# Layer 1 attention: exponentials laid out with the head innermost, one reduction for the sum over heads

### What is the reference?

```python
def _L1_xattn_ref(query, key, value, Wq_w, Wq_b, Wk_w, Wk_b, Wv_w, Wv_b, Wo_w, Wo_b):
    Q = query @ Wq_w.T + Wq_b
    K = key @ Wk_w.T + Wk_b
    V = value @ Wv_w.T + Wv_b
    ...
    Qh, Kh, Vh = (split_heads(Q), split_heads(K), split_heads(V))
    scale = 1.0 / jnp.sqrt(jnp.float32(HEAD_DIM))
    energy = jnp.einsum('bhqd,bhkd->bhqk', Qh, Kh) * scale
    attn = jax.nn.softmax(energy, axis=1)
    out = jnp.einsum('bhqk,bhkd->bhqd', attn, Vh)
    out = out.transpose(0, 2, 1, 3).reshape(b, -1, D_MODEL)
    return out @ Wo_w.T + Wo_b
...
x = x + jnp.tanh(g_xattn[1]) * _L1_xattn_ref(_layernorm(x, axis=-1), ctx_1024, ctx_1024, ...)
```

### Which lines change?

The exponentials of a chunk are stored as tokens x heads, head innermost, in place of heads x tokens. The sum over heads is one reduction along the innermost axis in place of four additions of halves. The subtraction, the exponentials out of PSUM and the value matmuls address the new layout, with 16 elements (64 bytes) between neighbouring tokens; GpSimd's multiplication runs through it in its order, with the reciprocal repeated 16 times.

```diff
--- before.py
+++ after.py
@@ -154,7 +154,8 @@
         BVO = AR[:, A_BC + 2 * D:A_BC + 3 * D].bitcast(BF16)
         ONE3 = OHX[:, 3, :]
         NEG = ar(A_BC + 3 * D, P)
-        EH = [ar(A_E + 1600 * i, QUAD, QUAD * TQ) for i in range(3)]
+        EH = [ar(A_E + 1600 * i, TQ, H) for i in range(3)]
+        EQ = [e.rearrange("p t (a h) -> p a h t", a=QUAD) for e in EH]
         XN = ar(A_XN, NT, D)
         NSC = ar(A_NS, D)
         ATV = [AT[:, i, :].rearrange("p (k t) -> p k t", k=KD) for i in range(2)]
@@ -415,9 +416,9 @@
             def head_weights(b, par, wait, more):
                 for ch, (k0, kn) in enumerate(KCH):
                     pool.wait_ge(sem("rcp_done1"), 3 * b + ch + 1)
-                    e = EH[ch][0:kn].rearrange("p a (h t) -> p (a h) t", h=QUAD)
-                    r = SMH[0:kn, ch, :].rearrange("p (a t) -> p a t", a=1)
-                    nc.gpsimd.tensor_tensor(e, e, r.to_broadcast([kn, H, TQ]), ALU.mult).then_inc(sem("p_done1"), 1)
+                    e = EH[ch][0:kn]
+                    r = SMH[0:kn, ch, :].unsqueeze(2)
+                    nc.gpsimd.tensor_tensor(e, e, r.to_broadcast([kn, TQ, H]), ALU.mult).then_inc(sem("p_done1"), 1)
                     if ch == 1 and more:
                         blockdiag(1, b + 2, par, wait)
 
@@ -619,9 +620,11 @@
                     if not first:
                         act.wait_ge(sem("pv_done1"), 3 * (b - 1) + ch + 1)
                     act.wait_ge(sem("neg_done1"), 3 * b + ch + 1)
-                    nc.scalar.activation(EH[ch][0:kn, 2:4, :], PS[0:kn, 2:4, 0:N4], ACT.Exp).then_inc(sem("psum_exp1"), 1)
+                    nc.scalar.activation(EQ[ch][0:kn, 2:4], PS[0:kn, 2:4, 0:N4].rearrange("p a (h t) -> p a h t", h=QUAD),
+                                         ACT.Exp).then_inc(sem("psum_exp1"), 1)
                     act.wait_ge(sem("sub_done1"), 6 * b + 2 * ch + 2)
-                    nc.scalar.activation(EH[ch][0:kn, 0:2, :], EH[ch][0:kn, 0:2, :], ACT.Exp).then_inc(sem("exp_done1"), 1)
+                    v = EH[ch][0:kn, :, 0:8]
+                    nc.scalar.activation(v, v, ACT.Exp).then_inc(sem("exp_done1"), 1)
                     if ch == 0 and not last:
                         k_evac(1, b + 1, 1 - par, 0)
                         k_evac(1, b + 1, 1 - par, 1)
@@ -1033,17 +1036,11 @@
             apply(NQ - 1, X)
 
 
-            ch1 = Chain(dve, sem("attn_chain1"))
-
             def head_sum(b, c):
 
                 kn = KCH[c][1]
                 dve.wait_ge(sem("exp_done1"), 3 * b + c + 1)
-                e, s8, s4, s2 = EH[c][0:kn], wk(0, 800)[0:kn], wk(800, 400)[0:kn], wk(1200, 200)[0:kn]
-                ch1(nc.vector.tensor_tensor(s8.rearrange("p (a n) -> p a n", a=2), e[:, 0:2], e[:, 2:4], ALU.add))
-                ch1(nc.vector.tensor_tensor(s4, s8[:, 0:400], s8[:, 400:800], ALU.add))
-                ch1(nc.vector.tensor_tensor(s2, s4[:, 0:200], s4[:, 200:400], ALU.add))
-                nc.vector.tensor_tensor(SMH[0:kn, c, :], s2[:, 0:TQ], s2[:, TQ:2 * TQ], ALU.add).then_inc(
+                nc.vector.tensor_reduce(SMH[0:kn, c, :], EH[c][0:kn], axis=AX.X, op=ALU.add).then_inc(
                     sem("hsum_done1"), 1)
                 dve.wait_ge(sem("hsum_done1"), 3 * b + c + 1)
                 nc.vector.reciprocal(SMH[0:kn, c, :], SMH[0:kn, c, :]).then_inc(sem("rcp_done1"), 1)
@@ -1069,7 +1066,7 @@
                         dve.wait_ge(sem("pv_done1"), 3 * (b - 1) + c + 1)
 
                     for bk in range(2):
-                        ins = nc.vector.tensor_tensor(EH[c][0:kn, bk, :].rearrange("p (h t) -> p h t", h=QUAD), s4[:, bk],
+                        ins = nc.vector.tensor_tensor(EQ[c][0:kn, bk], s4[:, bk],
                                                       MXH[0:kn].unsqueeze(1).to_broadcast([kn, QUAD, TQ]), ALU.subtract)
                         ins.then_inc(sem("sub_done1"), 1)
                     if c or not first:
@@ -1079,11 +1076,8 @@
 
             attn1(0, 0, True, False)
             with dve.Fori(0, (NT - 2) // 2) as r:
-                ch1.begin(18 * r + 6)
                 for h in range(2):
                     attn1(2 * r + h + 1, 1 - h, False, False)
-                assert ch1.n == 18
-            ch1.begin(18 * ((NT - 2) // 2) + 6)
             attn1(NT - 1, 1, False, True)
             head_sum(NT - 1, 2)
             wo_add1(NT - 1, 1)
@@ -1499,9 +1493,8 @@
                 for g in range(8):
                     q, c8 = g % 4, g // 4
                     for j in range(2):
-                        e = (2 * c8 + j) * TQ
                         ins = mm(PS[32 * q:32 * q + 32, 4 + c8, 0:TQ], VP[par][0:kn, c, j, 32 * g:32 * g + 32],
-                                 EH[c][0:kn, q, e:e + TQ],
+                                 EH[c][0:kn, :, 4 * q + 2 * c8 + j],
                                  start=(c == 0 and j == 0), stop=(c == 2 and j == 1), skip_group_check=True)
                 ins.then_inc(sem("pv_done1"), 1)
```

### What does the profiler show before the change?

One profiled execution on the slowest core, in us unless ns is written; L12 is line 12 of the kernel. 1 busy time (PEld: TensorE's weight loads), 2 busy tenths in 40 slices (PEclk: granted clock), 3 DMA queues, 4 the chain that ended last, 5 costly groups with the idle time before them and its releaser, 6 DMA issues.

```text
span 1721.4 us, 27079 instructions
## 1 busy us (share of the span) xinstructions
PE 1455.1 (85%) x9110; PEld 894.5 (52%) x9111; DVE 974.3 (57%) x2085; ACT 603.2 (35%) x1477; POOL 464.6 (27%) x338
## 2 busy tenths in 40 slices
PE   5999999999699389999999678899898344999980
PEld 3566666666466345555555345555555232666650
DVE  3566666666865710000000269999999677555546
ACT  2566666666121022222222133333333102343430
POOL 2000000000100111111111115566566405555540
PEclk9899999999899589999999889999999655999995
DMA  8000000000300700000000350000000230222226
GB/s 281 17 18 17 9 17 17 17 9 1 118 10 20 266 25 24 24 21 24 21 24 21 106 183 19 17 17 26 17 17 0 75 113 16 79 79 78 77 68 190
DMA packets 62534, 93.86 MB, mean 55 GB/s; under 512 B 6689, under 2 KB 43497, under 8 KB 62497
## 3 DMA queue, kind: packets, MB, share of 16 engines
q1 hardware_dynamic: 53184, 67.94, 12.3%
q0 software_dynamic: 9312, 25.44, 4.8%
HBM read 75.72 MB, written 17.63 MB: 54 GB/s over the span
## 4 chain that ended last, share of the span: by engine, by line
PE 69%; DVE 14%; issue 7%; ACT 3%; DMA 2%; POOL 2%; SPq 2%; DVEq 0%; ACTq 0%; POOLq 0%
PE PS L1398 7%; PE PS L1410 7%; PE PS L1559 6%; PE PS L1439 6%; PE PS L1250 6%; PE PS L1240 6%; PE PS L1264 5%; PE PS L1190 4%; DVE head_max L1065 3%; PE PS L1340 3%; PE PS L1488 3%; PE PS L1180 3%; DVE work L1043 2%; PE PS L1331 2%; SPq L192 2%
## 5 line engine op out<-in xcount | busy, mean ns | idle before, releaser
L420 POOL TENSOR_TENSOR arena<-arena,head_sum 121x1600 f32<-121x1600 f32 (+1 forms) x48 | 171.4, 3570 | 147.2 <-DVE head_sum L1049 147.2
L770 DVE TENSOR_REDUCE neg_max<-PS 100x2 f32<-100x722 f32 x128 | 116.1, 908 | 130.6 <-PE PS L1240 130.5
L350 POOL DMA_INDIRECT work<-tokens,token_of_row x97 | 94.2, 971 | 271.0 <-PE PS L1385 258.2
L978 DVE TENSOR_TENSOR work<-work,PS 128x512 f32<-128x512 f32 x32 | 22.0, 687 | 234.5 <-PE PS L1410 234.5
L526 ACT ACTIVATE work<-PS,neg_max 100x361 f32<-100x361 f32 x256 | 140.7, 560 | 2.0 <-DVE neg_max L770 2.0
L341 POOL TENSOR_TENSOR arena<-arena,consts 128x200 f32<-128x200 f32 x64 | 45.9, 737 | 342.1 <-PE PS L1240 335.3
L357 POOL DMA_INDIRECT pairs_y<-work,pair_of_row x97 | 95.8, 987 | 143.9 <-ACT work L579 143.0
L1398 PE MATMUL PS<-arena,work 128*128 x516 | 130.5, 385 | 0.0
L1250 PEld LDWEIGHTS PS<-consts,work 100*121 100x121 f32 x768 | 92.5, 187 | 69.4 <-issue 49.8
L508 ACT ACTIVATE arena<-PS 121x600 f32<-121x600 f32 x128 | 85.9, 671 | 121.0 <-PE PS L1250 121.0
L1559 PE MATMUL PS<-arena,work 128*128 x260 | 124.0, 599 | 0.0
(11 more groups left out here) (203 smaller groups left out, 2522.1 us busy)
## 6 DMA issues: line engine op xcount, KB each, us to landing
arena<-in_L_ffn_w SPq DMA_DIRECT2D x40, 512.0 KB, 8.9
arena<-in_ctx_t SPq DMA_DIRECT2D x32, 361.0 KB, 3.0
arena<-in_L_ffn_wg SPq DMA_DIRECT2D x8, 1024.0 KB, 8.3
arena<-pairs_y SPq DMA_DIRECT2D x8, 800.0 KB
arena<-in_L_ffn_w SPq DMA_DIRECT2D x16, 256.0 KB, 9.1
tokens<-arena SPq DMA_DIRECT2D x8, 400.0 KB
work<-pairs_y SPq DMA_DIRECT2D x16, 200.0 KB
arena<-in_L_xattn_w SPq DMA_DIRECT2D x2, 1024.0 KB, 11.7
```

Of the source, the lines that this page charges most:

```text
L420: nc.gpsimd.tensor_tensor(e, e, r.to_broadcast([kn, H, TQ]), ALU.mult).then_inc(sem("p_done1"), 1)
```

### How long did it take before?

| what | value |
|---|---|
| median of 3 runs | 1726.26 us (1724.44 to 1729.05) |
| profiled execution | 1723.64 us, span 1721.4 us |
| TensorE matmul busy | 1455.1 us, 85% |
| VectorE busy | 974.3 us, 57% |
| ScalarE busy | 603.2 us, 35% |
| GpSimd busy | 464.6 us, 27% |
| layer 1 attention | about 1025 to 1350 us of the span, granted TensorE clock 1.00 |

### What happened to the run time?

Slower: a run takes 2.4% more time than it did.

The changed kernel takes 1767.46 us (median of 4, 1765.55 to 1768.77), the kernel before 1725.35 us beside it: ratio 1.0241, interval 1.022 to 1.0261, 42.1 us slower. The loss lies in the layer 1 attention. From the first maximum over heads to the last the stage took 1343.8 - 1025.9 = 317.9 us before; the row of the same instruction (shortest, median and longest in ns, first and last start in us) after gives 1393.0 - 1025.4 = 367.6 us, 49.7 more.

The account below looks back on a forecast made before the run. The prediction took TensorE's own work to bound the layer 1 attention, with VectorE nearly level. Only TensorE's wait for the maximum would come back: 1726.3 - 11.4 = 1715 us, range 1709 to 1762.

Parts of the forecast that it names:

- full pace is a little likelier: Layer 1 value matmuls: reading SBUF with 64 bytes between elements costs nothing extra; faster 0.48 against slower 0.43.
- The strongest way to the other side: Layer 1 value matmuls: reads at half pace, 0.93 us more in each of 48 chunks, 45 us, 1760 us; slower 0.43.
- The gain of the reduction: VectorE's sum over heads: 2941 ns of additions become 1790 ns, 55 us over 48 chunks, nearly all off the path.
- the 11.4 us of TensorE's wait for the maximum: Layer 1 matmuls subtracting the maximum: their wait for VectorE, 9.1 us in 260, comes back over 16 tiles' 326 us.
- the 0.7 that was predicted: Layer 1 attention: each tile's share of the 11.4 us of wait expected back over 16 tiles of about 20.4 us.

### Why was the prediction wrong?

The prediction forecast a gain of 11 us, to 1715 us with a range up to 1762 us, from VectorE's shorter sum. The kernel became 42 us slower, 1767 against 1725 us.

**The main cause.** The new layout puts 64 bytes between neighbouring tokens, and two instructions on TensorE's path pay for it. ScalarE's exponential out of PSUM writes so and takes 1.51 us in place of 0.84; TensorE's next scores wait for it 47 times in the stage, 19.8 us in all before and 51.8 us after. The 32 value matmuls of a chunk read so and take 1.57 us in place of 0.93. With the exponential's order of writing turned round, so that it writes 8 neighbours in a row, and nothing else, the kernel took 1722.8 us. With the matmuls reading neighbouring elements instead, which multiplies weights of mixed heads and tokens and so only shows the cost, it took 1738.1 us. With both, it took 1700.6 us. A tile at full clock takes 19.13 us with both, 1.91 more with the read and 2.03 more with the write.

**The step that failed: "full pace is a little likelier".** The prediction held that the value matmuls read SBUF 64 bytes apart as fast as neighbours, so its sum had no term for the new step. The only row it named on a step was VectorE's maximum, which reads PSUM 400 bytes apart in 1.79 us. That was evidence for PSUM only. A reduction of the same shape and step out of SBUF took 3.08 us, and 1.79 us where its elements were neighbours. The value matmuls themselves took 0.97 to 1.00 us a chunk where they read 8 bytes apart, 1.64 to 1.67 at 16 bytes and 1.57 at 64.

**The strongest way to the other side was half of it.** The prediction priced a slower read at 0.93 us a chunk, 45 us in all, and a time of 1760 us. The mechanism was right and the term too large: the read costs 0.64 us a chunk, 31 us. What it had no term for is ScalarE. It named the 64 byte writes and gave them no price, and it said that beside the wait for the maximum all of TensorE's work runs in a row. The waits of the kernel before, from 1030 to 1290 us (us in total, times, longest), show TensorE's next scores standing for this very exponential:

```profile
PE PS L1479 <- ACT arena L622: 16.5, 39, 0.5
```

Its 0.675 us x 48 = 32.4 us is the largest single item. That 1760 us came within 8 us of the measured time was luck: the read was priced too high, the write not at all, the gain at less than half, and the clock not at all.

**The gain of the reduction was under-sized.** The prediction took the new reduction to last as long as the maximum over heads, 1.79 us. That held, but only with the head innermost: with the reduction alone, in the old layout, the kernel took 1729.1 us, no gain at all. And what came back was not the 11.4 us of TensorE's wait for the maximum but 24.2 us, the distance of 1700.6 us from the kernel before. The term had counted only the matmuls' row of the waits for the maximum, 9.1 us in 260. The weight loads of the same matmuls had a row of their own, in the same stretch and columns:

```profile
PEld PS L1488 <- DVE head_max L1065: 22.5, 29, 1.3
...
PE PS L1488 <- DVE head_max L1065: 9.1, 19, 0.7
```

Where the wait is gone, the subtraction also starts a little before the projections' end. In the kernel with both edits it starts at 1140.71 us, 0.17 before the end that the row gives for the projections (1138.18 + 2.70), and takes 1.51 us in place of 1.60 to 1.61 behind a wait. A tile so fell from 20.4 to 19.13 us, 1.3 us in place of the 0.7 that was predicted. That makes 19.1 of the 24.2 us (the stage from the first maximum to the last, 317.9 against 298.8 us). Of the rest, 3.0 us lie behind the last maximum (377.6 against 374.6 us in the profiled executions), where the last sums and GpSimd's multiplications are in no one's shadow: before, the first addition of the last chunk alone took 3.80 us beside GpSimd's multiplication (median of the 48: 1.73). What is left, about 2 us, is ahead of the stage or within the spread of the runs.

```profile
1350.58 3.55 POOL L420 TENSOR_TENSOR arena<-arena,head_sum 121x1600 f32<-121x1600 f32 x1 [3.05 <-DVE head_sum L1049]
...
1351.18 3.80 DVE L1043 TENSOR_TENSOR work<-arena 119x800 f32<-119x800 f32 x1
```

**The rest of the loss went with a lower clock.** From the first maximum to the last the stage took 317.9 us before, 298.8 with both edits, 323.4 with the write mended, 333.8 with the read mended and 367.6 in the changed kernel. So the shorter sum took 19.1 us off the 317.9; on 298.8 the read alone puts 24.6 and the write alone 35.0, which makes 358.4; 9 us are missing to 367.6. The tiles say the same within a few us: 13 in a row in the changed kernel, from 1046.04 to 1357.50 us, took 311.5 us, 11.6 more than 13 x 23.07 us (19.13 + 1.91 + 2.03, the parts at full clock). Five of them took 22.97 to 23.16 us, the other eight 24.2 to 25.5. By 16 tiles of 1.91 and 2.03 us more, 6 us would be missing from the stage; so the term is 6 to 12 us. In the changed kernel the granted clock of 40 us windows fell to 0.91 and 0.96. Within one it was 1.00 from 1141 to 1144 us, 0.51 from 1144 to 1146 and 1.00 again from 1149 to 1152, and eight matmuls that began at 1144.32 us took 4.23 us in place of 2.70. With either cost mended it was 1.00 from 1040 to 1300 us, in the changed kernel 0.94. Why it fell is not settled; no run changes the clock by itself. From 1101 to 1141 us TensorE was busy for 37.45 us at 1.00 with the write mended, for 34.95 us at 0.91 in the changed kernel and for 33.4 us at 1.00 with the read mended: the clock did not follow the busy time.

### What carries over to other kernels?

A change of layout is priced at every instruction that touches the buffer, reader and writer, before the one that it is made for; the ones on the critical path decide, here a write of ScalarE that the shares of busy time (35%) don't call attention to. Where the producer can walk in another order, try the long step on its PSUM side and runs of neighbours on its SBUF side: that edit alone was worth 44.6 us here, 32.4 of them the exponential's own time (837 ns in place of 1512). What a wait was worth lay here between its matmul row (0.7 us a tile) and its weight load row (1.8), so take both for the range.

### What did the runs show of the hardware?

- Reading PSUM with 400 bytes between elements: ScalarE's exponential of 800 elements took 837 ns so (its edit alone) and 837 ns over neighbours (the kernel before), and VectorE's maximum over 1600 elements took 1.76 to 1.83 us so in all eight kernels. Reading SBUF: VectorE's sum over 1600 elements took 3.08 us with 400 bytes between them (the reduction alone) and 1.79 us over neighbours (the changed kernel).
- Writing SBUF 64 bytes apart, in the changed kernel, ScalarE's 800 elements took 1.51 us in place of 0.84 in the kernel before, and VectorE's 400 elements 0.83 in place of 0.57.
- Between the steps that were run the cost came at once: TensorE's reads with 8 bytes between elements took 0.97 to 1.00 us (0.93 over neighbours) and ScalarE's writes in runs of four elements (16 bytes) 0.84 us (0.84 in the kernel before); 16 bytes from element to element took 1.64 to 1.67 and 1.51 to 1.54 us, 64 bytes 1.57 and 1.51. Steps between 8 and 16 bytes, and single writes 8 bytes apart, were not run.
- In the tail the granted clock was 0.50, from 1360 to 1363 us before and from 1406 to 1408 us in the changed kernel. There the 32 value matmuls took 1.58 us with neighbouring elements (0.93 at 1.00) and 1.60 with 64 bytes between them (1.57 at 1.00). That with the long step the reads are their limit is an estimate from these four numbers. The rows of the kernel before and of the changed one:

```profile
1360.78 1.58 PE L1503 MATMUL PS<-arena 119*32 119x100 f32 x32 [5.01 <-POOL arena L420]
...
1406.33 1.60 PE L1496 MATMUL PS<-arena 119*32 119x100 f32 x32 [2.83 <-POOL arena L421]
```

- GpSimd's multiplication of 1600 elements took 3.57 us in the kernel before and with the reduction alone, and 2.92 us in the other six kernels, where its second operand, the reciprocal, is repeated along the innermost axis. In the body of the stage it lay off the path; in the tail TensorE stands until it ends, 5.01 us ahead of the last value matmuls before and 2.83 after.
